# A state-space scan's projections, taps and GpSimd round are put at other places between the scans

### What is the reference?

```python
h = layernorm(x) * (1 + ca) + sa
xz = h @ Wi.T + bi;  x_in, z = xz[..., :256], xz[..., 256:]
u  = silu(causal_conv(x_in, 4 taps) + conv_b)
dt = softplus(x_in[..., :32] @ Wdt.T + bdt)
for t: s = s * exp(dt[t] * A) + dt[t] * Bm * u[t];  y[t] = sum_n s * Cm
x = x + ga * ((y * silu(z)) @ Wo.T + bo + h * Dv.mean())
```

### Which lines change?

The output projection comes at scan 7 rather than 4, dt at 1 and 4, h at 10, z at 13 and 22, x at 16 and 19. x0 and x1 are made two groups ahead (as h is), so those of group 1 are made before the first scan. The second half's taps come at 22 to 25, the first's at 7 to 10; exp and ln of softplus at 12 and 13, the silus at 30, the root of the normalisation at 6. GpSimd's round in each group is reordered: the centring of a group comes one round earlier, at the end of a round, and the taps of the two halves are added at two places.

```diff
-    PE_AT = {"out": 4, "x0": 5, "x1": 7, "dt0": 10, "dt1": 12, "z0": 15, "z1": 18, "h": 21}
+    PE_AT = {"dt0": 1, "dt1": 4, "out": 7, "h": 10, "z0": 13, "x0": 16, "x1": 19, "z1": 22}
-    AHEAD = {"out": -1, "h": 2}
+    AHEAD = {"out": -1, "h": 2, "x0": 2, "x1": 2}
-    TAP_AT = {13: (0, 0), 14: (0, 1), 15: (0, 2), 16: (0, 3), 18: (1, 0), 19: (1, 1), 20: (1, 2), 21: (1, 3)}
-    EXP_AT, LN_AT, SILU_AT = PE_AT["dt1"] + LAG + 1, PE_AT["z1"] + LAG, PE_AT["z1"] + LAG + 1
-    ROOT_AT = 12
+    TAP_AT = {7: (0, 0), 8: (0, 1), 9: (0, 2), 10: (0, 3), 22: (1, 0), 23: (1, 1), 24: (1, 2), 25: (1, 3)}
+    EXP_AT, LN_AT, SILU_AT = 12, 13, 30
+    ROOT_AT = 6
@@ tensor, before the groups
-            front("h", 1)
+            for k in ("h", "x0", "x1"):
+                front(k, 1)
@@ scalar, drain_x
-                    act.wait_ge(tap_ready, 8 * (g - 1))
+                    act.wait_ge(tap_ready, 8 * (g - 2) + 4 * (h + 1))
@@ scalar, before the groups
             drain_h(1)
+            drain_x(0, 1)
+            drain_x(1, 1)
@@ gpsimd, centre
                 if g == 2:
                     pool.wait_ge(x_late, 16)
+                else:
+                    pool.wait_ge(x1_ready, 2 * g - 5)
@@ gpsimd, the round
+            centre(2)
             for g in range(NG):
                 if g + 2 < NG:
-                    centre(g + 2)
+                    normalise(g + 2)
+                if g + 1 < NG:
+                    add_taps(g + 1, 0)
+                    add_soft(g + 1)
+                    set_first(g + 1, 0)
+                    set_first(g + 1, 1)
                 if g > 0:
                     add_mix(g - 1)
-                if g + 2 < NG:
-                    normalise(g + 2)
                 pool.wait_ge(drained, unit["h", g] + 1)
                 add_skip(g)
                 if g + 1 < NG:
-                    add_taps(g + 1)
-                    add_soft(g + 1)
-                    set_first(g + 1, 0)
-                    set_first(g + 1, 1)
+                    add_taps(g + 1, 1)
+                if g + 3 < NG:
+                    centre(g + 3)
             add_mix(NG - 1)
```

More of the change, by code:

```diff
@@ L219, in scan_phase @@
     unit, n_units = {}, 0
-    for k, g in [(k, 0) for k in FRONT] + [("h", 1)]:
+    for k, g in [(k, 0) for k in FRONT] + [("h", 1), ("x0", 1), ("x1", 1)]:
         unit[k, g] = n_units
@@ L565, in normalise, with add_taps @@
                 nc.gpsimd.tensor_tensor(c, c, rstd[:].unsqueeze(2).to_broadcast([P, GT, D]), ALU.mult).then_inc(normed, 1)
[L567 to L573, removed]
+            def add_taps(g, h):
+                for k in range(1, DCONV):
+                    n = (g - 1) * 6 + h * 3 + k - 1
+                    pool.wait_ge(tap_ready, (g - 1) * 8 + h * 4 + k + 1)
+                    wait(pool, tap_added, n)
+                    nc.gpsimd.tensor_tensor(u[:, h, :], u[:, h, :], tap[n % 2][:], ALU.add).then_inc(tap_added, 1)
             def add_soft(g):
```

### What does the profiler show before the change?

One profiled execution on the slowest core, in us unless ns is written; L12 is line 12 of the kernel. 1 busy time (PEld: TensorE's weight loads), 2 busy tenths in 40 slices (PEclk: granted clock), 3 DMA queues, 4 the chain that ended last, 5 costly groups with the idle time before them and its releaser, 6 DMA issues. The chain is left out here.

```text
span 1576.9 us, 22341 instructions
## 1 busy us (share of the span) xinstructions
PE 1217.6 (77%) x8384; PEld 704.3 (45%) x8384; DVE 1053.4 (67%) x1757; ACT 845.4 (54%) x1146; POOL 776.5 (49%) x670
## 2 busy tenths in 40 slices
PE   5698989898999998876588887654204999999953
PEld 2243333333333333325455555544202777767642
DVE  5799898989898999968646767677301434343423
ACT  3887878787878787528845554533101333333310
POOL 6453545454545151212223332057772888787880
PEclk8899999999999999996669999555556999999985
DMA  6000000000000000009200000011113555555437
GB/s 248 1 0 0 1 0 0 1 0 0 1 0 1 0 0 1 0 8 364 78 2 4 4 3 3 1 40 54 54 53 96 81 88 82 78 76 79 54 33 218
DMA packets 80462, 71.23 MB, mean 45 GB/s; under 512 B 7760, under 2 KB 70640, under 8 KB 79984
## 3 DMA queue, kind: packets, MB, share of 16 engines
q1 hardware_dynamic: 50928, 46.62, 9.7%
q0 software_dynamic: 27136, 19.15, 9.1%
q10 hardware_dynamic: 2304, 4.20, 0.7%
HBM read 28.99 MB, written 40.96 MB: 44 GB/s over the span
## 5 line engine op out<-in xcount | busy, mean ns | idle before, releaser
L736 DVE TENSOR_TENSOR_SCAN g<-a,w 128x1024 f32<-128x1024 f32 x256 | 563.4, 2266 | 30.4 <-PE yp L347 21.9
L347 PE MATMUL yp<-g,diag_cb 128*128 128x512 f32 x1024 | 475.4, 609 | 44.0 <-DVE g L736 42.4
L475 ACT ACTIVATE a<-dt,A 128x1024 f32<-128x1024 f32 x256 | 285.0, 1145 | 93.3 <-DVE g L736 93.1
L347 PEld LDWEIGHTS yp<-g,diag_cb 128*128 128x128 f32 x1024 | 190.7, 193 | 318.8 <-issue 246.1
L1507 POOL DMA_INDIRECT sums<-eyo,etoken x160 | 250.6, 1566 | 46.3 <-issue 42.0
L1454 ACT ACTIVATE ehid<-e_pH 128x512 f32<-128x512 f32 x160 | 95.6, 597 | 214.6 <-PE e_pH L1436 214.6
L1470 DVE TENSOR_SCALAR eyo<-e_pY,eweight 128x128 f32<-128x128 f32 x160 | 45.1, 344 | 188.6 <-DMA sums<-eyo,etoken 134.6
L1319 POOL DMA_INDIRECT slots<-orows,oidx x128 | 123.0, 961 | 94.6 <-DVE oidx L1280 55.9
L1443 PEld LDWEIGHTS e_pY<-w,ehid 128*128 128x128 f32 x1280 | 149.1, 192 | 18.7 <-issue 18.7
L1436 PE MATMUL e_pH<-exT,w 128*128 128x512 f32 x320 | 148.2, 607 | 7.7 <-DVE exT L1462 7.6
L1443 PE MATMUL e_pY<-w,ehid 128*128 128x128 f32 x1280 | 149.2, 275 | 0.0
(11 more groups left out here) (203 smaller groups left out, 1828.4 us busy)
## 6 DMA issues: line engine op xcount, KB each, us to landing
slots<-blank SPq DMA_DIRECT2D x20, 528.0 KB, 5.7
exr<-slots SPq DMA_DIRECT2D x40, 264.0 KB, 3.0
sums<-blank SPq DMA_DIRECT2D x13, 512.0 KB, 6.7
w<-in_w SPq DMA_DIRECT2D x16, 256.0 KB, 3.8
bufH<-sums SPq DMA_DIRECT2D x8, 512.0 KB, 7.2
out<-cfo ACTq DMA_DIRECT2D x16, 256.0 KB, 3.8
bufH<-in_x SPq DMA_DIRECT2D x1, 3072.0 KB, 14.9
bufX<-in_xT SPq DMA_DIRECT2D x1, 3072.0 KB, 22.0
```

The source lines that it names most:

```text
L347: i = nc.tensor.matmul(yp[h][:, q * CH:(q + 1) * CH], E.diag_cb[:, h, n, :], g_[j % G_RING][:, q * CH:(q + 1) * CH], start=(n == 0), stop= ...
L475: nc.scalar.activation(a[j_ring(g, j)][:], dt[g % 2][:, h, :], ACT.Exp, scale=E.A[:, h, n:n + 1]).then_inc(decay_ready, 1)
L736: nc.vector.tensor_tensor_scan(g_[j % G_RING][:], a[j_ring(g, j)][:], w[:], 0.0, ALU.mult, ALU.add).then_inc(scanned, 1)
```

### What were the times without the change?

| | |
|---|---|
| time, median of 3 runs | 1576.12 us (1575.26 to 1580.63) |
| profiled execution's own time | 1578.81 us |
| its span | 1576.9 us |
| TensorE matmul busy | 1217.6 us (77%) |
| VectorE busy | 1053.4 us (67%) |
| ScalarE busy | 845.4 us (54%) |
| GpSimd busy | 776.5 us (49%) |
| the scans, 256 of 2266 ns | 563.4 us |
| the sums of states, 1024 matmuls of 609 ns | 475.4 us |

### What happened to the run time?

Faster: a run takes 1.1% less time than it did.

The kernel after takes 1561.07 us (1559.58 to 1561.2, 4 runs) against 1577.97 us of the kernel before in the same comparison: ratio 0.9891, 95% interval 0.9869 to 0.9912, so 16.9 us less. The span of the profiled execution fell from 1576.9 to 1559.3 us (17.6 us).

What follows compares the result with a forecast made beforehand. VectorE's scan chain was taken as the bound, with waits for TensorE's sums to be won: -20 us in groups 1 to 4, -10 in 5 and 6, about -4 in group 0, +7 in the prologue, net -27: 1549 us, range 1541 to 1561.

Steps and rivals of the forecast that it cites:

- the floor: Scan phase: the last group's 75.00 us, with one projection, against a steady group's 80.20 us; groups 1 to 4 lose 5 us each.
- 34 us won over the whole scan: Scan phase: groups 1 to 4 give 20 us, groups 5 and 6 give 10, group 0 about 4.
- the 5.2 us above the floor: Steady group of the scan: all of it is VectorE waiting for TensorE's sums, 1.38 and 1.34 us the largest.
- crowding and ScalarE's stand: Scans 4 to 21: eight crowded projections overrun four buffers; ScalarE drains late after standing 3.00 us for u*dt.
- TensorE's lag just fits four buffers at a spacing of three: Within a group: lag peaks near 4.6 us, about what four buffers of 2.18 us allow.
- GpSimd's new round: GpSimd in each group: 41 us of work ends near 65 us, ahead of the next root.
- The prologue: Before the first decay: x of group 1, two projections and two drains of 1.1 us in series, costs +7 us.
- The rival: Scan phase: busier TensorE granted clock 0.9, groups need 80 us or more, prologue's 7 us added: 1585 us; slower: chance 0.06.

### Why was the prediction right in direction and at the edge of its range, and where it missed?

**The outcome and its main cause.** The kernel went from 1577.97 to 1561.07 us because VectorE's scan chain no longer waits for TensorE's sums: 21.9 us of waits of scans and 11.1 us of waits of gates (the products of y with silu of z) became 0 and 2.1 us, and 3.0 us of waits of scans for ScalarE's decays went too, 34.0 us in all. Two parts of the change did this, and neither is shown to be the larger. The second half's taps placed behind their u*dt, moved alone in the kernel before, took away 17.8 us of these waits (1559.45 us); the change with only these taps put back took away 17.9 us (1576.09 us, ratio to before 0.9974; its trace is of the fastest of ten runs). Their times differ by much more, because only the second kernel has the two new losses below: its first scan started 6.3 us later than in the kernel before, and the small product of VectorE, slow when GpSimd's add lies over it, cost it 8.3 us.

**Right: what bounds the kernel and what can be won.** The prediction took the last group's 75.0 us as the floor of the steady group's 80.2 us and forecast 34 us won over the whole scan. It was 37.8 us: 20.4 us in groups 1 to 4 (forecast 20), 3.8 us in group 0 (forecast 4) and 13.6 us in groups 5 and 6 (forecast 10), whose granted clock rose from 0.96 and 0.98 to 1.00. With both losses below removed, two neighbouring group starts lie 75.1 us apart, which is that floor. One reading was too simple: the 5.2 us above the floor were all called waits for TensorE's sums, but in group 4 these are 3.8 us; 0.6 us is a wait for a decay, and the rest are small gaps.

**Right, with the weights open: crowding and ScalarE's stand.** It was said that projections crowded between scans 4 and 21 push TensorE past its four buffers, and that ScalarE adds to it by draining late after its 3 us stand (the second half's first tap came ahead of the u*dt that it waits for). Both are at work. The two largest waits of a group, 1.38 us ahead of the gate and 1.34 us behind it, belong to the stand: with the taps' move alone they vanished and groups 1 and 2 took 77.5 us, while about 1.7 us of waits (0.41, 0.69, 0.61) stayed. When spacing was given without the taps' move, the stand grew to 6.58 us in the group looked at, TensorE waited 3.91 us for a drain, and 1.4 us of waits for sums were left in the group. The step that TensorE's lag just fits four buffers at a spacing of three was right: no wait for sums was left but that of the last gate, and 2.23 us came back in each of groups 1 to 6 when dt stood at scans 4 and 6, though there TensorE also waited 0.46 us for a drain.

**Missed: GpSimd's new round.** The prediction asked of it only whether its 41 us end in time, which they do. It didn't ask what VectorE does at the same moment. In the new order the add of skip to residual (128x1024, 2.35 us) lies over the second half's u*dt. The first instruction of that, four columns wide, took 1.77 to 2.35 us instead of 0.17 in seven groups, 12.0 us of the chain. With one wait more, which puts the add behind u*dt, all sixteen took 0.17 us and the kernel 1552.61 us. That the overlap with this add is the cause is shown. Why it holds the small product back isn't shown. The traces give three facts on it. The two ended 0.03 us apart (254.06 and 254.09 us). With dt at scans 4 and 6, where GpSimd's multiplications by skip lay over it instead, the small product took at most 0.45 us. And a GpSimd add of the same form (245.46 us, 2.35 us) did not lengthen the scans: the thirteen that it lies among took 28.41 us, 2.19 us a piece, and the three from 255.26 us, with GpSimd idle, 6.64 us, 2.21 a piece. This is the failed step: the prediction put the new place of GpSimd's add at nothing, and it cost 12.0 us, more than the whole 9 to 10 us between the forecast and the measured gain.

**The prologue, a little undersized.** For x of group 1 ahead of the first decay +7 us was forecast; the first scan started 8.1 us later (3.78 and 1.98 us of projections, two drains of 1.1 us, and the hand-overs). It was seen as the price of the change, but it was the price of a place: with the two drains behind the second and fourth decay the kernel took 1553.93 us, 7.9 us less by the ratios. The first scan started 6.1 us earlier there; another 2.2 us came from group 0's small product, which the add no longer met.

**The sum again.** -27 forecast, +12.0 for the small products, +1.1 for the prologue, -3.8 for what the groups gave beyond the forecast: -17.7 us, where the spans differ by 17.6 us. The 1561.07 us stand at the very upper end of the range of 1541 to 1561 us (the ratio of 0.9891 on the 1576.12 us that the forecast started from gives 1558.9 us). The direction came from the mechanism; that the time stayed at the edge of the range was in part luck, for a term of 12 us that was not priced was in part offset by 3.8 us that were not forecast, nearly all of them in groups 5 and 6.

**The rival that did not come.** A lower clock for a busier TensorE was named as the way to end slower. TensorE's busy share of a steady group rose from 72.77 of 80.2 to 73.41 of 76.8 us, and the granted clock of groups 5 and 6 was 1.00 where it had been 0.96 and 0.98. A falling clock was seen in other kernels of this case, in two forms. Behind 3.91 us of waiting, in the kernel with the taps put back, a projection took 3.62 us instead of 1.88: the granted clock was 0.50 from 264.3 to 266.0 us. Whether the wait ahead of it brought that about isn't shown. In the kernel with only the taps moved, the granted clock was 0.50 from 326.0 to 328.0 us, though since 304 us TensorE had not stood for more than 0.41 us at a time; twelve sums took 7.11 us instead of 5.42, and group 3 took 79.2 us instead of 77.5. So the danger that the rival names is real for a neighbouring kernel. Why the kernel after was spared isn't shown.

### What carries over to other kernels?

When work is given a new order on GpSimd, lay its instructions over VectorE's, and not only against their own deadline. Here an overlap did not appear as a wait but as the duration of a small instruction (1.81 us instead of 0.17 in group 2), so compare the busy time of the bottleneck engine, window by window, where nothing in its program changed (76.38 us against 75.32). In an engine that runs ahead of the chain, place each instruction behind what it waits for, since all drains queue behind the one that stands: with the taps put back, TensorE waited 3.91 us for the drain of z0, which stood behind a tap that had waited 6.58 us. And work that is moved ahead of the loop needs a place that the first iteration doesn't wait for.

### What did the runs show of the hardware that was not expected?

A VectorE product of 128x4 elements took 2.35 us, 14 times its usual 0.17 us, when a GpSimd add of 2.35 us had started 0.03 us ahead of it (98.25 and 98.28 us, group 0 of the kernel after); in groups 1 to 6 it took 1.77 to 1.97 us. The times of the parts misled about their worth: the taps' move alone gave about 19 us, the rest alone 4 us, both together 17 us, while each part alone took away about 18 of the 34 us of waits; with the two losses removed, both together gave 38 us. And TensorE's granted clock fell to half (0.50 from 326.0 to 328.0 us, 0.51 from 405.0 to 407.0 us) in the middle of unbroken work: in groups 3 and 4 of the kernel with only the taps moved, at the same place in each, 38.9 us behind the start of the group, with no wait longer than 0.41 us in the four projections and their sums just ahead.
